# Convolution taps that read the projection's PSUM bank and write shifted columns

**Trace summary.** How to read it: one execution, slowest core, us unless ns; L and a number is a source line. 1 busy time by engine, 2 the same in 40 slices (tenths; PEclk the granted TensorE clock), 3 DMA queues, 4 the chain that set the end, 5 groups by cost and what they waited for, 6 DMA issues and landing times. The chain is left out here.

```text
span 983.1 us, 21380 instructions
## 1 busy us (share of the span) xinstructions
PE 742.6 (76%) x7769; PEld 519.6 (53%) x7769; DVE 552.7 (56%) x1454; ACT 439.2 (45%) x1239; POOL 305.4 (31%) x375
## 2 busy tenths in 40 slices
PE   0531699998898768978886555888787499969994
PEld 0430377776444446546553442655556477747763
DVE  2563233334667765465553646788879577545542
ACT  0121333333555643655543222778878354323331
POOL 1200000000011123333220206877442234257775
PEclk9999999999888975687889555999999699979997
DMA  8405386740000021111100000011000421122220
GB/s 276 94 0 125 77 150 126 138 86 1 0 1 1 1 85 57 44 59 51 55 1 1 0 0 1 25 33 36 7 2 5 191 100 33 33 63 71 74 70 20
DMA packets 39250, 53.89 MB, mean 55 GB/s; under 512 B 5196, under 2 KB 24144, under 8 KB 38640
## 3 DMA queue, kind: packets, MB, share of 16 engines
q1 hardware_dynamic: 35632, 46.20, 18.7%
q0 software_dynamic: 3520, 6.37, 2.2%
HBM read 43.62 MB, written 9.84 MB: 54 GB/s over the span
## 5 line engine op out<-in xcount | busy, mean ns | idle before, releaser
L1133 ACT ACTIVATE at_probs<-banks,at_least 128x96 f32<-128x96 f32 (+1 forms) x512 | 123.0, 384 | 31.7 <-DVE at_least L1173 22.8
L458 DVE TENSOR_TENSOR m_gated<-m_hidden,gate_rows 128x512 f32<-128x512 f32 x64 | 44.3, 692 | 93.2 <-ACT m_hidden L438 93.2
L404 PE MATMUL banks<-xnT,w 128*128 128x512 f32 x144 | 74.2, 608 | 23.4 <-PEq L262 23.4
L415 PEld LDWEIGHTS banks<-w,m_gated 128*128 128x128 f32 x576 | 74.2, 192 | 30.1 <-issue 30.1
L415 PE MATMUL banks<-w,m_gated 128*128 128x128 f32 x576 | 74.4, 275 | 0.0
L831 ACT ACTIVATE banks<-ss_cum_spread,minus_cum 128x64 f32<-128x64 f32 x256 | 63.1, 304 | 13.7 <-DVE ss_weights L882 13.6
L438 ACT ACTIVATE m_hidden<-banks 128x512 f32<-128x512 f32 x64 | 38.2, 597 | 67.7 <-PE banks L404 67.7
L1180 DVE STREAM_TRANSPOSE at_probsT<-at_probs 128x768 f32<-128x768 f32 x64 | 61.9, 967 | 2.9 <-ACT at_probs L1133 2.9
L1056 PE MATMUL banks<-at_k_pairs,at_q_heads 64*128 64x192 f32 x512 | 60.4, 361 | 1.6 <-POOL at_k_pairs L988 1.2
L635 DVE SCALAR_TENSOR_TENSOR sc_summed<-sc_padded,c,sc_summed 128x512 f32<-128x512 f32 (+1 forms) x72 | 50.4, 745 | 16.3 <-ACT sc_summed L566 15.7
L1173 DVE TENSOR_REDUCE at_least<-banks 128x8 f32<-128x768 f32 x48 | 45.0, 937 | 25.5 <-PE banks L1063 25.1
(11 more groups left out here) (233 smaller groups left out, 1682.6 us busy)
## 6 DMA issues: line engine op xcount, KB each, us to landing
gate_rows<-gates_by_expert SPq DMA_DIRECT2D x16, 1024.0 KB, 14.0
ss_cum_spread<-cum_rows SPq DMA_DIRECT2D x64, 128.0 KB, 2.8
sorted_x<-zeros SPq DMA_DIRECT2D x1, 2574.0 KB, 16.8
e_x<-sorted_x SPq DMA_DIRECT2D x39, 66.0 KB
w<-in_w SPq DMA_DIRECT2D x1, 2124.0 KB, 10.8
x<-in_x SPq DMA_DIRECT2D x8, 256.0 KB, 8.3
w_up<-in_w_up SPq DMA_DIRECT2D x1, 2048.0 KB, 8.8
w_down<-in_w_down SPq DMA_DIRECT2D x1, 2048.0 KB, 13.3
```

The source lines that it names most:

```text
L404: nc.tensor.matmul(ps_up[(n * UPS + m) % 4][:, :], w_up[:, m * P:(m + 1) * P], core.xnT[:, n * SEQ:(n + 1) * SEQ], start=True, stop=True). ...
L415: last = nc.tensor.matmul(ps_down[n % 2][:, c * P:(c + 1) * P], held[:, c * P:(c + 1) * P], w_down[:, m * P:(m + 1) * P], start=(m == 0 an ...
L458: nc.vector.tensor_tensor(gated[:, (n * UPS + m) % GATED, :], hidden[:, routed(n, m) % HELD, :], core.gate_rows[:, n % 2, m - 1, :], ALU.m ...
L1133: last = nc.scalar.activation(probs[:, z % PROBS, u, g * KEYS + lo:g * KEYS + hi], ps_score(z)[:, g // 2, u, g % 2, lo:hi], ACT.Exp, bias= ...
```

**Timings so far.**

| | us |
|---|---|
| time, median of 3 runs | 989.12 (987.98 to 1001.83) |
| the profiled execution's own time | 985.16 |
| its span | 983.1 |
| VectorE busy, whole span | 552.7 |
| ScalarE busy, whole span | 439.2 |
| TensorE matmuls busy, whole span | 742.6 |
| the stage that changes, 237 to 345 us: VectorE busy | 77.14 of 108 |
| the same: ScalarE busy | 62.58 of 108 |
| the same: matmuls busy | 90.24 of 108 |
| granted TensorE clock there, by stretches of 12 us | 0.72 to 1.00 |

**Reference program.**

```python
zxbcdt = u @ W_in.T
z0, x0 = zxbcdt[..., :D_INNER], zxbcdt[..., D_INNER:2 * D_INNER]
xBC = zxbcdt[..., 3 * D_INNER:3 * D_INNER + D_XBC]              # 288 channels
xBC_c = conv_general_dilated(transpose(xBC), conv_w, window_strides=(1,),
                             padding=[(D_CONV - 1, 0)], feature_group_count=D_XBC)   # D_CONV = 4
xBC = _silu(transpose(xBC_c) + conv_b)
...                                                              # scan over the tokens, norm, gate
mlp_skip = _silu(z0) * x0
return concatenate([mlp_skip, y], axis=-1) @ W_out.T
```

**Change tried.** The padded rows are gone, and with them ScalarE's copies and the zeros. A tap reads the bank from its first column and writes the sum from column 3 - k on, so it handles 509, 510 or 511 columns. TensorE writes the next sequence's projection into a bank only when the last tap of that group has read it.

```diff
-        padded = sb("padded", [P, 2, 3, PAD + SEQ])
         summed = sb("summed", [P, 2, 3, SEQ])
...
                 def project_conv(n, m):
                     wait(pe, s.first_tap, 3 * (n - 1) + m + 1)
+                    wait(pe, s.taps_done, 9 * (n - 1) + TAPPED[m])
                     nc.tensor.matmul(ps_xbc[m][:, :], w_xbc[:, m * P:(m + 1) * P],
...
                     wait(act, s.silu_done, 3 * (n - 2) + m + 1)
-                    nc.scalar.activation(padded[0:r, u, m, PAD:], ps_xbc[m][0:r, :], ACT.Copy)
                     nc.scalar.activation(summed[0:r, u, m, :], ps_xbc[m][0:r, :], ACT.Identity, bias=conv_b[0:r, m:m + 1],
                                          scale=conv_w[0:r, TAPS * m + PAD:TAPS * m + TAPS]).then_inc(s.first_tap, 1)
...
-                nc.vector.memset(padded[:, :, :, 0:PAD], 0.0).then_inc(s.pads_zero, 1)
-                dve.wait_ge(s.pads_zero, 1)
...
-                    nc.vector.scalar_tensor_tensor(summed[0:r, u, m, :], padded[0:r, u, m, k:k + SEQ],
-                                                   conv_w[0:r, TAPS * m + k:TAPS * m + k + 1], summed[0:r, u, m, :],
+                    late = PAD - k
+                    nc.vector.scalar_tensor_tensor(summed[0:r, u, m, late:], ps_xbc[m][0:r, 0:SEQ - late],
+                                                   conv_w[0:r, TAPS * m + k:TAPS * m + k + 1], summed[0:r, u, m, late:],
                                                    ALU.mult, ALU.add).then_inc(s.taps_done, 1)
```

More of the change, by code:

```diff
@@ L488, in skip_conv_phase @@
         TAPPED = [5, 6, 9]
-        names = "z_mm x0_mm silu_z_done skip_done out_mm added pads_zero xbc_mm first_tap taps_done silu_done turned kept"
+        names = "z_mm x0_mm silu_z_done skip_done out_mm added xbc_mm first_tap taps_done silu_done turned kept"
         s = type("Sems", (), {k: sem(k) for k in names.split()})
```

**Outcome.** New time over old: 1.005, so close to no change.

The changed kernel took 990.46 us (median of 12 runs, 987.76 to 993.79), the kernel before 986.25 us in the same comparison. The ratio is 1.005, with a 95% interval of 1.0032 to 1.0068: slower by half a per cent.

The account below looks back on a forecast made before the run. Neither engine is full; a loop over TensorE, ScalarE and VectorE sets the phase's pace. Starting the taps 0.94 us sooner in 8 sequences saves 7.5 us, giving 982 us, 8 times in 10 between 974 and 990.

Parts of the forecast that it names:

- What is saved should reach the end, less what the granted clock moves: Whole kernel: phases follow one another, so the 7.5 us saved should reach the end, less clock effects (0.72 to 1.00).
- The start of the sums, 0.94 us sooner per sequence: Convolution phase: without ScalarE's copies the run of eight taps starts about 0.94 us earlier; 7.5 us over 8 sequences.
- the freed ScalarE bringing these transposes forward: Convolution phase: ScalarE time freed brings SiLU and the transposes forward, worth a few tenths at most.
- The taps keep their length: VectorE's taps: reading PSUM instead of SBUF, they should keep about 0.745 us each.
- The rival that a tap from PSUM costs 0.2 us more: VectorE's taps: 72 of them cost 14.4 us against 7.5 saved, kernel 996 us; no chance of its own given.
- The held banks do not bind: Next projection: already follows the second x0, which waits for a multiply behind all nine taps, so held banks cost nothing.

**Why the prediction was wrong.**

It forecast 982 us: ScalarE's copies stand ahead of the first taps, without them each of 8 sequences starts its run of taps 0.94 us sooner, and these 7.5 us reach the end; the changed kernel took 990.46 us against 986.25 us, a ratio of 1.005 (1.0032 to 1.0068).

**Main cause.** The convolution phase became 11.65 us shorter (107.51 to 95.86 us), and the scan phase behind it, whose code was not touched, 17.73 us longer (191.68 to 209.41 us). From the fourth of the scan's 8 sequences on, TensorE's clock falls to half, 1.2 instead of 2.4 GHz, once per sequence in the kernel before (20.5 us a sequence) and twice in the changed one (23.9 us a sequence). Up to there the scan takes the same in both (57.39 and 57.74 us), most of it in one stretch at half clock. Together that makes about 126 us at half clock instead of 92, and half of the difference is 17 us. Small shifts of the scan's start tip the loop into one rhythm or the other; that the faster convolution phase did it by such a shift is inferred, since four runs show that it is neither the PSUM reads nor the pace as such. The old kernel with about 2 us of idle fills on GpSimd ahead of the scan took 1003.06 us, with two drops per sequence and a scan phase of 208.17 us. The changed kernel with 2.6 us of idle fills there took 977.62 us, with one drop and 192.20 us. With four products on TensorE there in place of the fills, it took 990.96 us and kept two drops. With ScalarE's copies put back, while the taps still read PSUM, it took 987.21 us and had one drop.

The Trainium skill, page "TensorE: Matmul & The Clock Gate", section "HAM oscillation — how this bites in real kernels", tells of a loop whose waits between bursts of matmuls bring the clock down again in every turn, so that the cost is paid each time. The traces here agree for one drop: from the fourth sequence on it begins inside TensorE's wait of 3.3 us, once per sequence in both kernels. The changed kernel's second drop does not stand at such a wait; ahead of the one looked at TensorE had waited 0.71 us. Filling the wait of 3.3 us with unread products brought the clock of the scan phase from 0.70 to 0.81 and the time to 981.94 us.

**"What is saved should reach the end, less what the granted clock moves": the step that failed.** The forecast gave the clock no price and looked at it in the convolution phase alone, although 92 of the scan's 191.68 us were at half clock in the trace before. It moved twice. In the convolution phase it helped: two drops inside the run of sequences went away (clock 0.90 to 0.98), which made 11.65 us out of a saving of about 5. This phase gained more than forecast, but by the clock and not by the mechanism that was forecast. In the scan phase the clock took 17.7 us.

**The start of the sums, 0.94 us sooner per sequence: right at the start, partly given back.** At full clock, first tap to first tap went from 11.98 to 11.28 us, so 0.70 us were saved, or 4.9 us over the seven steps from the first to the eighth sequence, where 7.5 were forecast. From the projection to the first tap 0.61 us were saved (2.58 to 1.97), and in the nine taps 0.35 (6.78 to 6.43); 0.27 were given back between the last tap and the next projection (2.61 to 2.88 us). The timeline shows where. Kernel before:

```profile
324.52 0.44 PE L532 MATMUL banks<-consts,sc_x_act 128*128 128x128 f32 x2 [1.54 <-ACT c_all L578]
...
325.06 0.68 DVE L612 TENSOR_TENSOR sc_skip<-banks,sc_silu_z 128x512 f32<-128x512 f32 x1
...
325.79 1.13 PE L510 MATMUL banks<-xnT,w 128*128 128x512 f32 x2
```

Changed kernel:

```profile
280.14 0.44 PE L532 MATMUL banks<-consts,sc_x_act 128*128 128x128 f32 x2 [1.06 <-ACT c_all L577]
280.21 0.67 DVE L609 TENSOR_TENSOR sc_skip<-banks,sc_silu_z 128x512 f32<-128x512 f32 x1
...
281.20 1.13 PE L509 MATMUL banks<-xnT,w 128*128 128x512 f32 x2
```

Before, the second x0 started as the multiply ended (325.74, 325.79). After, the multiply ended at 280.88, but the transposes of the sequence before had started only at 280.14, behind ScalarE's last SiLU, and x0 waited for them until 281.20. The forecast had the freed ScalarE bringing these transposes forward; against the earlier taps they came later.

**The taps keep their length: right.** 741 ns from PSUM, 745 ns from SBUF. The rival that a tap from PSUM costs 0.2 us more is refuted. The Trainium skill, page "VectorE: DVE Perf Modes", "Rules for kernel authors", offers two ways for elementwise work on a matmul's output: to read PSUM at the basic rate, or to copy it to SBUF first if many operations follow. With fp32 and three tap reads per bank the copy bought nothing per read here.

**The held banks do not bind: right.** All nine taps of a sequence end before the next projection is issued, at 291.57 and 294.45 us in one sequence of the changed kernel, and no wait of a projection for a tap stands in its trace.

What stays open: by what rule the course of the clock at the scan's start leads to one rhythm or the other, and whether TensorE's rest there matters or only the time. Idle work of 1 to 2.6 us ahead of the scan tipped it in both directions. The seven traces without products added inside the scan sort by one thing, found afterwards and tested by no run: the time from VectorE's first `ss_weights` instruction of the scan's fourth sequence to the end of the long stretch at half clock. Where it was 6.8 to 7.7 us, one drop per sequence followed (the kernel before, also with 1 us of fills; the changed one with the copies back, and with 2.6 us of fills); where it was 8.7 to 9.9 us, two (the changed kernel, also with the four products; the old one with 2 us of fills).

**What to carry to other kernels.**

Before a saving is carried through to the end, read the granted clock of every later phase: one that spends half of its time at half clock can lose or win more by a shift of its start than the change brings. When a phase that was not touched changes its length, compare its matmul busy time and its clock, then add a microsecond or two of idle work ahead of it in both kernels; if the times jump by far more than the delay, the change has to be judged apart from the rhythm (here 977.62 us with the good one, 2.6 us of idle work included). Filling a recurring wait of TensorE with unread products is a test of what the clock costs, as long as the places where TensorE does not wait are counted apart.

**What was not expected of the hardware.**

- The same loop ran in two steady rhythms of the clock, 20.5 and 23.9 us per sequence, and kept the one it took in the fourth sequence to the end of the phase. The drop that both have begins inside a wait of TensorE of 3.3 us; the slower one's second drop, where it was looked at, came after a wait of 0.71 us.
- One microsecond of idle time ahead of a phase made the old kernel 14.5 us slower in the median (1000.91 against 986.38 us), and 2.6 us made the changed one 12.8 us faster (977.62 against 990.46 us).
- TensorE at work ahead of that phase, four more products, did not have that effect (990.96 us).
